# Rotary embedding of q and k: two projections and a table along partitions, against one projection turned along the free axis and transposed

## The diff under test

q and k of the first attention are projected once, token-major (tokens on partitions, channels along the free axis). VectorE multiplies the bank with the cosine table in one instruction and, reading every other element of the bank, with the sine table in two; GpSimd adds; TensorE transposes the sum into a bank of its own (`q_T`, `k_T`), from which ScalarE takes the high part and VectorE the low. The low part of that k moves from GpSimd to VectorE, and that of the second attention's k from VectorE to GpSimd. Two of fourteen weights are no longer loaded, tables shrink, the normalisation's two instructions signal once. The lists of banks and the order of calls in the bodies of all five engines are new; the gate, v and the scores of the first attention are now made a pass later in the code's numbering (u and not n), and all of the second feed-forward in one pass (i).

```diff
             def a_q(u):
...
-                channel_major(bank, (("a_q", 0), ("a_q", P)), AB.x_hi)
+                token_major(bank, "a_q", AB.x_hi)
...
-            def a_q_rot(u):
-                bank = r.bank("q_rot")
...
-            def a_k_rot(u):
-                bank = r.bank("k_rot")
...
+            def a_q_T(u):
+                bank = r.bank("q_T")
+                if r.reused(u, "q_T"):
+                    pe.wait_ge(*r.free(u, "q_T"))
+                pe.wait_ge(*S["a_qk"].after(u, 1))
+                transposes(bank, rotated[0]).then_inc(r.filled("q_T"), 1)
+
+            def a_k_T(u):
...
+                pe.wait_ge(*S["a_qk"].after(u, 2))
+                transposes(bank, rotated[1]).then_inc(r.filled("k_T"), 1)
...
             def a_rotate(u, i):
-                item = ("q", "q_rot", "k", "k_rot")[i]
+                item = ("q", "k")[i]
                 bank = r.bank(item)
                 dve.wait_ge(*r.full(u, item))
-                dve.tensor_tensor(rows(products[i]), rows(bank[:]), table(i), ALU.mult).then_inc(r.drained(item), 1)
+                dve.tensor_tensor(by_head(products[2 * i]), by_head(bank[:]), table(2 * i), ALU.mult)
+                for turn in range(2):
+                    ins = dve.tensor_tensor(by_head(products[2 * i + 1])[:, :, turn:HD:2], by_head(bank[:])[:, :, 1 - turn:HD:2],
+                                            turned(2 * i + 1, turn), ALU.mult)
+                ins.then_inc(r.drained(item), 1)
 
             def a_qv_low(u):
+                bank = r.bank("q_T")
+                dve.wait_ge(*S["a_qv_hi"].after(u))
                 for par in range(2):
-                    dve.wait_ge(*S["a_qv_hi"].after(u, par + 1))
-                    dve.scalar_tensor_tensor(AB.qv_lo[:].rearrange("p c s a t -> p (c s) a t")[:, :, par, :],
-                                             rows(rotated[0]), cols[:, COL["even"] + par:COL["even"] + par + 1],
...
+                    ins = dve.scalar_tensor_tensor(AB.qv_lo[:].rearrange("p c s a t -> p (c s) a t")[:, :, par, :],
+                                                   rows(bank[:]), cols[:, COL["even"] + par:COL["even"] + par + 1],
...
+            def a_k_low(u):
+                bank = r.bank("k_T")
+                dve.wait_ge(*S["a_k_hi"].after(u))
+                dve.tensor_tensor(flat(AB.k_lo), bank[:], raw(flat(AB.k_hi)), ALU.subtract).then_inc(r.drained("k_T"), 1)
...
             def a_scores(u, s):
...
-                    pe.wait_ge(*S["a_qv_lo"].after(u))
-                    pe.wait_ge(*S["a_k_lo"].after(u))
+                    pe.wait_ge(*r.read(u, "q_T"))
+                    pe.wait_ge(*r.read(u, "k_T"))
```

More of the change, by code:

```diff
@@ L54 @@
 BANK_ITEMS = {
[12 rows of a table removed]
+    "bank0": [["a_score0", 0], ["a_score4", 0], ["rough3", 1], ["rough6", 1], ["c_score1", 1], ["a_out", 0], ["x_T", -1],
+        ["c_y_T", 1], ["q_T", -1]],
+    "bank1": [["a_score2", 0], ["a_o", 0], ["hidden2", 2], ["c_score0", 1], ["hidden5", 2], ["c_o_T0", 1], ["c_o1", 1],
+        ["recept", 0]],
+    "bank2": [["gate", 0], ["c_x_T", 1], ["hidden1", 2], ["a_o_T", 0], ["rough4", 1], ["hidden4", 2], ["c_score4", 1],
+        ["c_v", 0], ["c_out", 1]],
[6 rows of a table added]
 }
@@ L358, in body @@
                 n = group(k + 1)
+                u = group(k)
                 i = group(k - 2)
@@ L361, in body @@
                     load_ctx(n)
+                if u is not None:
+                    mask(u)
+                if n is not None:
                     load_x(n)
@@ L517, in a_q @@
                 pe.wait_ge(*S["a_x_hi"].after(u))
-                channel_major(bank, (("a_q", 0), ("a_q", P)), AB.x_hi)
+                token_major(bank, "a_q", AB.x_hi)
             def a_q_lo(u):
                 pe.wait_ge(*r.read(u, "x_T"))
-                channel_major_lo(r.bank("q"), (("a_q", 0), ("a_q", P)), AB.x_lo).then_inc(r.filled("q"), 1)
-            def a_q_rot(u):
-                bank = r.bank("q_rot")
[L526 to L533, removed]
+                token_major_lo(r.bank("q"), "a_q", AB.x_lo).then_inc(r.filled("q"), 1)
             def a_k(u):
@@ L539, in a_k @@
                 pe.wait_ge(*S["a_c_hi"].after(u))
-                channel_major(bank, (("a_k", 0), ("a_k", P)), c_hi)
+                token_major(bank, "a_k", c_hi)
             def a_k_lo(u):
                 pe.wait_ge(*r.read(u, "ctx_T"))
-                channel_major_lo(r.bank("k"), (("a_k", 0), ("a_k", P)), c_lo).then_inc(r.filled("k"), 1)
-            def a_k_rot(u):
-                bank = r.bank("k_rot")
[L548 to L555, removed]
+                token_major_lo(r.bank("k"), "a_k", c_lo).then_inc(r.filled("k"), 1)
+            def a_q_T(u):
[6 more added lines that the diff above has]
+                bank = r.bank("k_T")
+                if r.reused(u, "k_T"):
+                    pe.wait_ge(*r.free(u, "k_T"))
+                pe.wait_ge(*S["a_qk"].after(u, 2))
+                transposes(bank, rotated[1]).then_inc(r.filled("k_T"), 1)
             def a_scores(u, s):
@@ L859, in body @@
                 i = group(k - 2)
-                if i is not None:
+                if j is not None:
+                    b_mix(j)
+                    b_mix_lo(j)
+                if u is not None:
+                    a_k_T(u)
+                    a_gate(u)
+                    a_gate_lo(u)
+                if i is not None:
+                    x3_T(i)
+                if u is not None:
+                    a_v(u)
+                    a_scores(u, 0)
+                    a_v_lo(u)
+                if i is not None:
+                    d_hidden(i, 0)
+                if j is not None:
+                    c_x_T(j)
+                if i is not None:
+                    d_hidden_lo(i, 0)
+                if u is not None:
+                    a_scores(u, 1)
+                    a_attend(u, 0)
+                if j is not None:
+                    c_q(j)
+                    c_q_lo(j)
+                if i is not None:
+                    d_hidden(i, 1)
+                    d_hidden_lo(i, 1)
+                if u is not None:
+                    a_attend(u, 1)
+                if j is not None:
+                    c_rough(j, 0)
+                if u is not None:
+                    c_k(u)
+                    a_o_T(u)
+                if i is not None:
+                    d_down(i, 0)
+                if u is not None:
+                    c_k_lo(u)
+                if j is not None:
+                    c_rough(j, 1)
+                if i is not None:
+                    d_hidden(i, 2)
+                    d_down_lo(i, 0)
+                    d_hidden_lo(i, 2)
                     d_hidden(i, 4)
[L862 to L865, removed]
+                    d_hidden(i, 3)
+                    d_down(i, 1)
+                    d_down_lo(i, 1)
                 if j is not None:
@@ L880, in body @@
                 if i is not None:
[L881 to L885, removed]
+                    d_hidden(i, 5)
+                    d_down_lo(i, 2)
                 if u is not None:
@@ L888, in body @@
                     a_out_lo(u)
[L889 to L892, removed]
+                if i is not None:
+                    d_hidden_lo(i, 5)
                 if j is not None:
@@ L897, in body @@
                 if i is not None:
+                    d_down(i, 3)
+                if n is not None:
+                    x_T(n)
+                if i is not None:
+                    d_down_lo(i, 3)
                     d_down(i, 4)
@@ L935, in body @@
                     c_out_lo(j)
+                if n is not None:
+                    a_q_T(n)
                 if u is not None:
                     b_recept(u)
-                if n is not None:
-                    a_v(n)
-                if u is not None:
                     b_recept_lo(u)
[L942 to L982, removed]
             pe.wait_ge(load, 16 * NLOAD)
@@ L1032, in a_qv_high @@
             def a_qv_high(u):
-                act.wait_ge(*S["a_qk"].after(u, 1))
+                bank = r.bank("q_T")
+                act.wait_ge(*r.full(u, "q_T"))
                 for par in range(2):
-                    by_parity(AB.qv_hi, rotated[0], par).then_inc(S["a_qv_hi"].sem, 1)
+                    by_parity(AB.qv_hi, bank[:], par).then_inc(S["a_qv_hi"].sem, 1)
             def qv_high(j):
@@ L1053, in a_k_hi @@
             def a_k_hi(u):
-                act.wait_ge(*S["a_qk"].after(u, 2))
-                act.activation(flat(AB.k_hi), rotated[1], ACT.Copy).then_inc(S["a_k_hi"].sem, 1)
+                bank = r.bank("k_T")
+                act.wait_ge(*r.full(u, "k_T"))
+                act.activation(flat(AB.k_hi), bank[:], ACT.Copy).then_inc(S["a_k_hi"].sem, 1)
             def osb(it, item, dst):
@@ L1181, in body @@
                 if j is not None:
+                    c_k_hi(j)
+                    b_th(j)
+                if u is not None:
+                    a_k_hi(u)
```

(157 more changed lines are left out.)

177 lines of the change are left out of this document (37 added, 140 removed), and 18 rows, old and new, of the table BANK_ITEMS.

## The program it belongs to

```python
def _xpos(x, downscale):
    ...
    sin_s = jnp.repeat(sin * scale, 2, axis=-1)
    cos_s = jnp.repeat(cos * scale, 2, axis=-1)
    x1, x2 = (x[..., ::2], x[..., 1::2])
    rot = jnp.stack((-x2, x1), axis=-1).reshape(x.shape)
    return x * cos_s + rot * sin_s
...
q = jnp.einsum('bld,hde->bhle', query, W_Q)
k = jnp.einsum('bld,hde->bhle', key, W_K)
v = jnp.einsum('bld,hde->bhle', value, W_V)
q = _xpos(q, downscale=False)
k = _xpos(k, downscale=True)
sim = jnp.einsum('bhnd,bhsd->bhns', q, k) * _decay_mask(L, H)[None]
ret = jnp.einsum('bhns,bhsd->bhnd', sim, v)
```

## The kernel as it stood

| what | us |
|---|---|
| time, median of 3 runs | 1707.54 |
| the profiled execution's own time / its span | 1709.15 / 1707.3 |
| PE (TensorE) busy over the span | 1580.4 (93%) |
| DVE (VectorE) busy over the span | 1366.3 (80%) |
| ACT (ScalarE), POOL (GpSimd) busy over the span | 969.6 (57%), 965.0 (57%) |
| stretch 600 to 1100 us: PE, DVE, ACT, POOL busy | 490.37, 423.30, 300.79, 297.95 |
| stretch 600 to 1100 us: granted TensorE clock | 1.00 of full speed |
| stretch 0 to 60 us, 1660 to 1708 us: PE busy | 10.5, 32.66 |

### One profiled run, no edit

The page is one execution under the profiler, slowest core; times in us unless marked ns, Lnnn a source line. Parts: engine busy times, 40 slices in busy tenths (PEclk is TensorE's granted clock), DMA queues, the critical chain, the costliest instruction groups (busy, mean ns, idle before and its releaser), DMA issues.

```text
span 1707.3 us, 53088 instructions
## 1 busy us (share of the span) xinstructions
PE 1580.4 (93%) x18690; PEld 1469.6 (86%) x18690; DVE 1366.3 (80%) x2703; ACT 969.6 (57%) x1819; POOL 965.0 (57%) x1652
## 2 busy tenths in 40 slices
PE   0579999999999999999999999999999999999986
PEld 0468999999999999999999999999999999999975
DVE  5377888888888888888888888888888888888852
ACT  3145665655556565565665555566655556656542
POOL 4345655565566556555655655565565556556542
PEclk9789999999999999999999999999999999999997
DMA  6000000000000000000000000000000000000000
GB/s 213 13 14 8 21 19 19 12 13 19 12 19 19 19 13 12 19 14 17 19 19 18 6 19 19 12 19 19 19 6 19 19 12 19 19 19 6 7 7 14
DMA packets 33743, 34.26 MB, mean 20 GB/s; under 512 B 2289, under 2 KB 33201, under 8 KB 33585
## 3 DMA queue, kind: packets, MB, share of 16 engines
q1 hardware_dynamic: 33712, 33.86, 6.4%
HBM read 25.47 MB, written 8.39 MB: 20 GB/s over the span
## 4 chain that ended last, share of the span: by engine, by line
PE 75%; POOL 12%; ACT 5%; issue 4%; DVE 2%; DMA 1%; SPq 0%; ACTq 0%; POOLq 0%; DVEq 0%
PE bank L405 22%; PE bank L412 10%; PE bank L438 6%; PE bank L421 6%; PE bank L842 6%; PE bank L587 4%; PE bank L781 4%; POOL ab_k_lo L1754 3%; PE bank L428 3%; PE bank L850 3%; PE bank L452 3%; POOL ab_y L1768 2%; POOL cd_t L1695 2%; PE bank L473 2%; ACT ab_qv_hi L1028 2%
## 5 line engine op out<-in xcount | busy, mean ns | idle before, releaser
L1749 POOL TENSOR_TENSOR h_lo<-cd_t,h_hi 128x256 fp32r<-128x256 f32 x192 | 144.3, 765 | 268.3 <-ACT h_hi L1154 265.0
L1139 ACT ACTIVATE cd_p<-bank,kcols 128x512 f32<-128x512 f32 x256 | 188.2, 777 | 46.9 <-PE bank L763 46.9
L1368 DVE TENSOR_TENSOR ab_p<-bank,decay 128x512 f32<-128x512 f32 x256 | 161.5, 683 | 37.9 <-PE bank L587 35.9
L1439 DVE TENSOR_REDUCE mx<-bank 128x4 f32<-128x512 f32 x256 | 159.1, 684 | 35.9 <-PE bank L721 35.9
L1147 ACT ACTIVATE cd_t<-bank 128x256 f32<-128x256 f32 x192 | 73.1, 382 | 87.7 <-PE bank L412 84.1
L1707 POOL TENSOR_TENSOR cd_xb<-x,bias 128x512 f32<-128x512 f32 x32 | 41.8, 1307 | 130.4 <-DMA out_x<-cd_xb 130.4
L842 PE MATMUL bank<-d_down_hi,h_hi 128*128 128x256 f32 x384 | 114.0, 319 | 0.6 <-ACT h_hi L1154 0.6
L405 PE MATMUL bank<-cd_x_hi,d_gate_hi 128*128 128x256 f32 x384 | 107.0, 299 | 2.3 <-ACT cd_x_hi L1016 1.6
L1715 POOL TENSOR_TENSOR ab_p<-cd_p 128x512 f32<-128x512 f32 x64 | 83.0, 1297 | 34.2 <-DVE cd_p L1339 34.2
L405 PE MATMUL bank<-cd_x_hi,d_gate_lo 128*128 128x256 f32 x384 | 101.2, 285 | 0.0
L405 PE MATMUL bank<-cd_x_hi,d_up_lo 128*128 128x256 f32 x384 | 101.2, 285 | 0.0
(11 more groups left out here) (300 smaller groups left out, 5926.2 us busy)
## 6 DMA issues: line engine op xcount, KB each, us to landing
cin<-in_ctx SPq DMA_DIRECT2D x32, 256.0 KB, 2.7
xin<-in_x SPq DMA_DIRECT2D x32, 256.0 KB, 2.7
out_x<-cd_xb SPq DMA_DIRECT2D x32, 256.0 KB, 2.2
decay<-in_decay SPq DMA_DIRECT2D x1, 1024.0 KB, 7.8
bias<-in_bias SPq DMA_DIRECT2D x1, 512.0 KB, 4.6
ab_p<-in_sel SPq DMA_DIRECT2D x1, 512.0 KB, 5.7
cd_p<-in_d_gate SPq DMA_DIRECT2D x2, 256.0 KB, 2.9
cd_t<-in_d_up SPq DMA_DIRECT2D x2, 256.0 KB, 5.0
```

The costliest lines, as they stand in the source:

```text
L1139: act.activation(flat(CD.p[:, g]), bank[:], ACT.Exp, bias=kcols[:, s, 1:2], scale=kcols[:, s, 0:1]).then_inc(r.drained(f"c_score{4 * s + g ...
L1368: dve.tensor_tensor(AB.p[:, g].rearrange("k c a q -> k c (a q)"), bank[:].rearrange("k (c n) -> k c n", c=NC), decay[:].rearrange("k (c h) ...
L1439: dve.tensor_reduce(mx[:].rearrange("q (c g) s a -> q g s c a", g=4)[:, g, s], bank[:].rearrange("q (c a k) -> q c a k", c=NC, a=2), AX_X, ...
L1749: pool.tensor_tensor(h_lo[:, i % 2, :], CD.t1[:, half_], raw(h_hi[:, i % 2, :]), ALU.subtract).then_inc(S["d_h_lo"].sem, 1)
```

## Measured

The kernel now needs 4.1% less time.

The kernel takes 1636.57 us (median of 4 runs, 1634.94 to 1641.62) against 1707.51 us before: a ratio of 0.9591, 95% interval 0.9568 to 0.9614, or 70.9 us less. The span of the profiled execution fell from 1707.3 to 1639.4 us.

A forecast was written before the change was run, and what follows sets the result against it. TensorE's gapless matmul queue was taken to bound the kernel: from 1707.51 us, 62 us of net work come off and 12 us of new waits are allowed, giving 1657 us, range 1634 to 1698 us.

The forecast's parts named there:

- What leaves this queue is gained in full, as long as the other engines keep up.: TensorE's steady stretch: some 49 us of a 50 us pass are matmuls without a gap, so removed work is all saved time.
- The waits that TensorE showed before, 5.8 and 2.9 us of 500: TensorE's only two waits in the steady stretch, each coming 10 times; read as leaving a gapless queue of matmuls.
- Removed 2.9, added 0.9, net 2.0 us a pass, 62 us.: TensorE per pass: 24 matmuls of q's and k's second projections go, two sets of four transposes come; 62 us over 32 passes.
- doesn't stand in the way by its sum: VectorE's busy time falls from about 42 to 41 us of a 48 us pass, so its total does not limit the kernel.
- The halves of the rotation: VectorE's four half-size rotation instructions, estimated 0.4 us each; with two whole ones of 684 ns, together 0.3 us more.
- The low part of q: VectorE's two low parts of q, 1287 ns each from SBUF; read from a bank they should save 1.2 us.
- the outcome that the prediction feared: New order makes TensorE wait in three or four places, 2.6 us a pass, ending about 1727 us; slower by over 0.2%: 0.18.
- 0.4 us a pass for new waits, 12 us.: Allowance for waits that the new order of calls might bring, which could not be read from the profile's rows.
- The longer chain from k's projection to the scores: Three multiplications, GpSimd's addition, a transpose and the low part, with VectorE's residuals and statistics between; covered by 0.4 us a pass.
- Fill and drain left as they are.: The kernel's start and end outside the steady passes: assumed unchanged.

## Review

### Why the prediction was right in its number, and which of its steps failed

The time of 1636.57 us is inside the range (1634 to 1698 us), near its lower end, 20 us below the likeliest value of 1657 us, and faster as forecast.

**The main cause.** Call x1 the normalised input of the first feed-forward, and x3 that of the second. A pass of the loop has a stretch, from TensorE's transpose of x1 to that of x3, in which TensorE's matmuls and a chain through VectorE and GpSimd were nearly equally long: 17.63 us in the kernel before, with TensorE waiting for 0.58 us at its end. All 24 matmuls that the change removes from a pass lay in this stretch. The change pays because it did two things together: it took matmuls off TensorE, and it gave the other engines an order and instructions with which x3's rows come sooner, and moved other work of TensorE's into the stretch. Leaving the second projections out of the kernel before, in its old order, gave 1723.02 us, and 1701.63 us, a ratio of 0.9957, once k's low product was moved so that its bank was finished in time; the new order with as many matmuls put back gave 1717.85 us, 1.0042; both together are 0.9591. Of the 2.0 us that a pass gained, 1.4 come from the stretch (17.63 to 16.25 us) and 0.6 from the rest of the pass, which lost work to it.

**"What leaves this queue is gained in full, as long as the other engines keep up."** The condition in this step failed. The waits that TensorE showed before, 5.8 and 2.9 us of 500, were read as room of no account. They showed a balance: the other engines came 0.58 us too late in each pass already, so without the second projections, in the old order, TensorE only waited longer, by 1.84 us ahead of the transpose of the second attention's y and by 1.05 us ahead of x3's. 7 of 91 us came through. In the kernel after the gain came through because its order kept the waits at 1.0 us a pass. The prediction did not derive this and allowed for it by a guess, so its number owes something to luck.

**Removed 2.9, added 0.9, net 2.0 us a pass, 62 us.** As a balance of TensorE's work this held (32 times 2.0 are 64 us and not 62). Without its waits the pass fell from 48.7 us (49.6 less 0.9) to 46.6 us (47.6 less 1.0), by 2.1 us. Running all eight transposes twice added some 0.8 us of work a pass, near the 0.9 us that was put down, but no time (0.9597 against 0.9591), since it filled waits. Putting 24 matmuls back into the new order cost 2.46 us a pass, not 2.9, since 0.4 us of it filled a wait.

**VectorE "doesn't stand in the way by its sum", falling from about 42 to 41 us a pass.** The halves of the rotation (estimated 0.4 us each) took 416 ns. The low part of q took 748 ns against 1287, the size that was expected, but the reason given, that it read SBUF and not a bank, is not the whole of it: an instruction of the same form with both operands in SBUF (128x512, VectorE's product with the gate) took 760 ns in the kernel before, while the two low parts of q, from 846.58 to 849.02 us, lay beside GpSimd's work from 847.10 to 850.18 us. And VectorE fell by 2.2 us a pass, to 39.8 (417.71 us of 500, times 47.6 us), because the token shift, which the diff doesn't edit, fell from 1031 to 482 ns: GpSimd no longer runs a sum beside it. Above all, the sum over the pass was the wrong measure. What counts is VectorE's order between x1 and x3. With the second projections left out, k's low product moved and GpSimd's low part of k cut, cutting VectorE's low part of q as well brought 1696.03 to 1673.74 us; moving GpSimd's sum for the second residual away from the shift brought that to 1643.73 us. In the kernel after, VectorE's low part of q put ahead of the statistics for x3, with no instruction added, gave 1767.26 us. Where that part stands is worth more than the whole gain of the change: this is the outcome that the prediction feared, from one place and not from three or four.

**GpSimd's role** was also mistaken at first in the experiments: its low part of k stood right ahead of x3's normalisation on the chain of waits, yet cutting it in the kernel before won 6 us (1702.29 us). With the second projections left out as well, the chain that ended in x3's rows ran through VectorE's shift and its low part of q.

**0.4 us a pass for new waits, 12 us.** Mis-sized: TensorE's waits rose from 8.7 to 10.2 us of 500, about 0.1 us a pass. The longer chain from k's projection to the scores, which I feared, makes TensorE wait at no score matmul in the steady stretch.

**Fill and drain left as they are.** Also mis-sized. The first store starts 3.8 us earlier (187.15 for 190.98 us), with two weights fewer to prepare: VectorE's statistics for the first group start at 44.54 us and not at 47.04. From the first store to the last, 31 intervals are 64.0 us shorter in all, about 2.06 each. Together that is the 67.9 us by which the span fell; the medians differ by 3 us more, as the profiled execution of after was the slowest of its four runs. So the 20 us below the likeliest value are, roughly, 8 us of waits that did not come, 6 us of the balance, 4 us of the fill and 3 us between the profiled execution and the median.

What stays open: how the 1.4 us of the stretch divide between the faster low part of q and its later place, the freed shift, and the k parts that traded engines. They were tested in the old order and, for the place alone, in the new one, not one by one in the new one.

### What to carry to other kernels

A small wait that comes once a pass, always at the same instruction, is the mark of a chain that is as long as the busiest engine's queue; before counting an engine's saved work as time, follow that chain from the last point where the engine led it to the point where it waits, and see whether the saved work lies beside it. In a hand-ordered pipeline the place of one instruction ahead of such a chain can be worth more than the work saved: removing matmuls from the old order brought 0.4%, the same with the other engines' order and load relieved nearly 4%. VectorE instructions with two SBUF operands should not be laid beside GpSimd's (the token shift took 1031 ns beside one and 482 ns apart from it), and reading one of the operands from PSUM is a way out, as the next section shows.

### What the runs showed of the hardware

An instruction that is held by the other engine can cost nearly as much when it is small. In the kernel before, VectorE's two low parts of q, 512 columns each, took 2.44 us beside GpSimd's work. In the old order without its second projections, with GpSimd's low part of k cut, its sum for the second residual moved, and those two instructions cut to 16 columns each, they took 1.94 us while GpSimd's additions ran back to back:

```profile
956.76 1.94 DVE L1341 SCALAR_TENSOR_TENSOR ab_qv_lo<-ab_p,cols,ab_qv_hi 128x16 fp32r<-128x16 f32 x2
```

```profile
956.09 1.33 POOL L1711 TENSOR_TENSOR ab_p<-cd_p 128x512 f32<-128x512 f32 x1
957.34 1.33 POOL L1765 TENSOR_TENSOR ab_y<-ab_t,ab_y 128x512 fp32r<-128x512 f32 x1
```

They ended at 958.70 us, just after the second addition at 958.67. Without the move of that sum the same two fell into a gap of GpSimd's, 972.04 to 972.55 us, and took 0.37 us:

```profile
972.04 0.37 DVE L1341 SCALAR_TENSOR_TENSOR ab_qv_lo<-ab_p,cols,ab_qv_hi 128x16 fp32r<-128x16 f32 x2
```

With one operand in PSUM such an instruction isn't held. In the kernel after, the first of q's two low parts, 512 columns again, begins while GpSimd's addition runs (to 816.35 us), and the two take 1.41 us:

```profile
815.79 1.41 DVE L1341 SCALAR_TENSOR_TENSOR ab_qv_lo<-bank,cols,ab_qv_hi 128x512 fp32r<-128x512 f32 x2
```

```profile
815.02 1.33 POOL L1705 TENSOR_TENSOR ab_p<-cd_p 128x512 f32<-128x512 f32 x1
```

And a wait can cost more than itself. In the kernel after with VectorE's low part of q put ahead of the statistics for x3, TensorE waited 2.76 us for x3's rows and began at 930.20 us; windows of that stretch (stretch, length, PE busy, granted clock, DMA share, GB/s):

```profile
928.00:930.00 2.00, 0.00 (x0) 1.00 0.00 0
930.00:932.00 2.00, 1.80 (x16) 0.85 0.00 0
932.00:934.00 2.00, 2.00 (x26) 0.50 0.00 0
934.00:936.00 2.00, 2.00 (x17) 0.80 0.00 0
936.00:938.00 2.00, 2.00 (x50) 1.00 0.00 0
```

The granted clock fell to half, 1.2 GHz, behind the wait: from 932 to 934 us throughout, and for a part of the 2 us on either side. From x3's transpose to the next one, at 935.60 us, TensorE took 5.40 us without a wait, for work that takes 3.96 us in after. That kernel waits 0.63 us at the same place and stays at full clock:

```profile
962.00:964.00 2.00, 1.50 (x12) 1.00 0.00 0
964.00:966.00 2.00, 2.00 (x34) 1.00 0.00 0
```

So the clock accounts for the 1.3 us by which this pass, from x3 to the next x1, was longer than in after (32.6 against 31.35 us), on top of the 2.6 us by which the stretch from x1 to x3 had grown.
